# State-space stage: dt products of two sequences on two row parts of the array, one logarithm per channel pair, and a new order of the products

### Which function is being tuned?

```python
xz = x @ W_in                                  # x normalised, (8, 512, 128) @ (128, 512)
xs, z = split(xz, 2)                           # 256 channels each
xs = silu(conv3(xs))                           # three taps along the tokens, channel by channel
xp = xs @ W_xproj                              # 64 dt columns, 16 of B, 16 of C
dt = softplus(dt_lo @ W_dt + b_dt)             # (8, 512, 64) @ (64, 256)
decay = exp(-dt.mean(-1)); Bx = Bp * xs.mean(-1)[..., None]
h = h * decay + Bx; S = h.sum(-1)              # scan along the tokens
y = tile(Cp * S[..., None]); y = (y - mean) * rsqrt(var + 1e-5) * ln_g + ln_b
x = x + (y * silu(z)) @ W_out
```

### What does the change do?

The `wide` rows of odd sequences are put on partitions 64 to 127 instead of 0 to 63 (with a second copy of the dt weights there), and the dt products of two sequences are issued in turn on the two row parts. After the exponentials, VectorE computes (1 + e0) * e1 + e0 for the two channel halves (`prod_dve`), and ScalarE takes one logarithm over 512 elements of it instead of one over 1024; the first of the two steps of `g_dve` is kept. In the turns, the norm's transposes stand before `a_pe` on TensorE, `chz` stands behind the convolution on VectorE and the norm between its two halves, and the copy `a_act` stands one turn later on ScalarE. Four of the eight `d_pe` move ahead of the tail's `v_pe` and the fifth directly behind it, the first three in bank 7; three are left behind `state_pe`. The rows for `in8`, `mean8` and `u8` take six DMAs instead of three.

```diff
+                cols, rows = (slice(DTR, WW), P) if b % 2 else (slice(0, NW), NW)
                 for c in range(DC):
-                    last = nc.tensor.matmul(bank[4][0:NW, :], w_wide[:, c, :], xs[b % 2][c], start=(c == 0), stop=(c == DC - 1))
+                    last = nc.tensor.matmul(bank[4][0:rows, :], w_wide[:, c, cols], xs[b % 2][c], start=(c == 0), stop=(c == DC - 1))
                 last.then_inc(s["wide_ps"], 1)
...
-            def dt_pe(b):
-                if b >= 3:
-                    nc.tensor.wait_ge(s["abs_act"], DC * (b - 2))
-                elif b == 0:
+            def dt_pe(k):
+
+                if k == 0:
                     nc.tensor.wait_ge(s["xs_sb"], DC * B)
-                elif b == 1:
                     nc.tensor.wait_ge(s["z_act"], DC * B)
-                else:
+                    nc.tensor.wait_ge(s["wide_sb"], 2)
+                elif k == 1:
                     nc.tensor.wait_ge(s["wide_sb"], B)
                     nc.tensor.wait_ge(s["a_sb"], B - 1)
-                need(nc.tensor, s["wide_sb"], b + 1)
+                    nc.tensor.wait_ge(s["abs_act"], DC)
+                else:
+                    nc.tensor.wait_ge(s["abs_act"], DC * (2 * k - 1))
                 for c in range(DC):
-                    last = nc.tensor.matmul(bank[2 * (b % 3) + c][:], w_dt[:, c * P:(c + 1) * P], wide[0:DTR, b, :], start=True, stop=True)
-                last.then_inc(s["dt_ps"], 1)
+                    for f in range(2):
+                        b, rows = 2 * k + f, slice(f * DTR, (f + 1) * DTR)
+                        done = nc.tensor.matmul(bank[2 * (b % 3) + c][:], w_dt[rows, c * P:(c + 1) * P], wide[rows, b, :], start=True, stop=True)
+                        if c == DC - 1:
+                            done.then_inc(s["dt_ps"], 1)
...
             def v_pe():
 
                 nc.tensor.wait_ge(s["dve_step"], DVE_AT["squares"])
                 nc.tensor.wait_ge(s["a_sb"], B)
-                nc.tensor.wait_ge(xnT_ready, f0 + B)
...
+            D_BANK = (7, 7, 7, 4, 5, 0, 1, 2)
 
             def d_pe(b):
 
-                if b < 6:
-                    nc.tensor.wait_ge(s["abs_act"], DC * (6 + b // 2))
-                elif b == 6:
-                    nc.tensor.wait_ge(s["dve_step"], DVE_AT["v_tok"])
+                if b == 0:
+                    nc.tensor.wait_ge(xnT_ready, f0 + B)
+                elif b < 3:
+                    nc.tensor.wait_ge(s["x_gate"], b)
                 else:
-                    nc.tensor.wait_ge(s["x_gate"], 1)
+                    nc.tensor.wait_ge(s["abs_act"], DC * (6 + (b - 3) // 2))
                 for i in range(TILES):
...
-                nc.scalar.wait_ge(s["e_sb"], b + 1)
-                nc.scalar.activation(e_all[:, b, :, :], e_all[:, b, :, :], ACT.Ln, bias=1.0).then_inc(s["ln"], 1)
+                nc.scalar.wait_ge(s["abs_sum"], E_AT[("prod", b)])
+                nc.scalar.activation(e_all[:, b, 0, :], e_all[:, b, 0, :], ACT.Ln, bias=1.0).then_inc(s["ln"], 1)
 
...
 
+            def prod_dve(v, b):
+
+                v.wait_ge(s["e_sb"], b + 1)
+                slot["chain"](nc.vector.scalar_tensor_tensor(out=e_all[:, b, 1, :], in0=e_all[:, b, 0, :], scalar=1.0, in1=e_all[:, b, 1, :],
...
+                                                             op0=ALU.add, op1=ALU.mult))
+                nc.vector.tensor_tensor(e_all[:, b, 0, :], e_all[:, b, 0, :], e_all[:, b, 1, :], ALU.add).then_inc(s["abs_sum"], 1)
+
             def g_dve(v, b):
 
                 v.wait_ge(s["ln"], b + 1)
-                slot["chain"](nc.vector.scalar_tensor_tensor(out=abs_sum[:, b, :], in0=abs_sum[:, b, :], scalar=0.5, in1=e_all[:, b, 0, :],
-                                                             op0=ALU.mult, op1=ALU.add))
-                nc.vector.tensor_tensor(abs_sum[:, b, :], abs_sum[:, b, :], e_all[:, b, 1, :], ALU.add).then_inc(s["g"], 1)
...
                     if b > 0:
                         wide_pe(b - 1)
+                    if b + 1 < B:
+                        norm_pe(f0 + b + 1)
                     if b > 1:
                         a_pe(b - 2)
-                    if b + 1 < B:
-                        norm_pe(f0 + b + 1)
                 dt_pe(0)
-                dt_pe(1)
                 wide_pe(B - 1)
                 a_pe(B - 2)
-                for b in range(2, 5):
-                    dt_pe(b)
+                dt_pe(1)
+                d_pe(0)
+                dt_pe(2)
                 a_pe(B - 1)
-                for b in range(5, B):
-                    dt_pe(b)
+                d_pe(1)
+                dt_pe(3)
+                d_pe(2)
+                d_pe(3)
                 v_pe()
-                d_pe(0)
-                d_pe(1)
+                d_pe(4)
                 for b in range(B):
                     mean_pe(b)
-                    if b == 2:
-                        d_pe(2)
-                d_pe(3)
                 state_pe()
-                for b in range(4, B):
+                for b in range(5, B):
                     d_pe(b)
 
             def scalar(c):
...
                     if b + 1 < B:
                         xn_act(b + 1)
+                    if b > 2:
+                        a_act(b - 3)
                     z_act(b)
                     if b > 0:
                         wide_act(b - 1)
-                    if b > 1:
-                        a_act(b - 2)
                     if b + 1 < B:
                         norm_act(f0 + b + 1, (b + 1) % 2)
                 abs_act(0)
                 xs_act(B - 1)
                 abs_act(1)
+                a_act(B - 3)
                 wide_act(B - 1)
                 exp_act(0)
                 a_act(B - 2)
...
-                    if b == 3:
+                    if b == 4:
                         a_act(B - 1)
                 for b in range(B):
                     ln_act(b)
...
                 w_bar_dve(v)
                 for b in range(B):
+                    conv_dve(v, b, 0)
+                    if b == 0:
+                        w_wide_dve(v)
+                    if b + 2 < B:
+                        norm_a(v, f0 + b + 2, b + 2)
+                    conv_dve(v, b, 1)
+                    if b == 1:
+                        w_gate_dve(v)
                     if b > 1:
                         chz_dve(v, b - 2)
-                    for c in range(DC):
-                        conv_dve(v, b, c)
-                    if b == 0:
-                        w_wide_dve(v)
+                chz_dve(v, B - 2)
+                for b in range(B + 2):
+                    if b > 1:
+                        prod_dve(v, b - 2)
+                    if b < B:
+                        abs_dve(v, b)
+                    if b == 3:
+                        chz_dve(v, B - 1)
+                        gate_dve(v, 0)
+                    if b == 5:
+                        gate_dve(v, 1)
+                    if b == 6:
+                        squares_dve(v)
+                    if b == 7:
+                        gate_dve(v, 2)
+                gate_dve(v, 3)
+                for b in range(B):
+                    g_dve(v, b)
                     if b == 1:
-                        w_gate_dve(v)
-                    if b + 2 < B:
-                        norm_a(v, f0 + b + 2, b + 2)
-                chz_dve(v, B - 2)
-                abs_dve(v, 0)
-                abs_dve(v, 1)
-                chz_dve(v, B - 1)
-                for b in range(2, B):
-                    abs_dve(v, b)
-                    if b == 5:
-                        squares_dve(v)
-                v_tok_dve(v)
-                gate_dve(v, 0)
-                g_dve(v, 0)
-                gate_dve(v, 1)
-                for b in range(1, B):
-                    g_dve(v, b)
-                gate_dve(v, 2)
+                        v_tok_dve(v)
                 scan_dve(v)
-                gate_dve(v, 3)
+                gate_dve(v, 4)
                 spread_dve(v)
```

More of the change, by code:

```diff
@@ L33 @@
 NVEC = 50
-N_ROWS, N_WEIGHTS = 9, 26
+N_ROWS, N_WEIGHTS = 9, 27
 HB = T // 2
@@ L99, in build @@
         w_x = sb("w_x", [P, DC, DTR + 2 * DS + 1])
-        w_dt = sb("w_dt", [DTR, DI])
+        w_dt = sb("w_dt", [P, DI])
         w_out = sb("w_out", [P, DC, E])
@@ L376, in load_weights @@
                 (w_x[:, :, 0:DTR + 2 * DS], a["L1_attn_W_xproj"].rearrange("(c p) n -> p c n", p=P)),
-                (w_dt[:], a["L1_attn_W_dt"]),
+                (w_dt[0:DTR, :], a["L1_attn_W_dt"]), (w_dt[DTR:P, :], a["L1_attn_W_dt"]),
                 (w_out[:], a["L1_attn_W_out"].rearrange("(c p) o -> p c o", p=P))]
@@ L2692, in ssm_phase @@
             C0, SUM_B, MEAN, U = DTR, DTR + DS, DTR + DS + 1, DTR + DS + 2
-            NW = U + 1
+            NW, WW = U + 1, P + DTR
+            low = lambda b, row: row - DTR * (b % 2)
+            STEPS_E = [w for b in range(B + 2) for w in ([("prod", b - 2)] if b > 1 else []) + ([("abs", b)] if b < B else [])]
```

(89 more changed lines are left out.)

### What did one profiled run look like?

How to read it: one execution, slowest core, us unless ns; L and a number is a source line. 1 busy time by engine, 2 the same in 40 slices (tenths; PEclk the granted TensorE clock), 3 DMA queues, 4 the chain that set the end, 5 groups by cost and what they waited for, 6 DMA issues and landing times.

```text
span 1429.9 us, 22504 instructions
## 1 busy us (share of the span) xinstructions
PE 1245.5 (87%) x7168; PEld 788.6 (55%) x7168; DVE 1118.6 (78%) x2379; ACT 880.5 (62%) x1535; POOL 509.3 (36%) x760
## 2 busy tenths in 40 slices
PE   6767999678999889898799989899998889889998
PEld 5557898312322223222378989666665445656665
DVE  6855978789999999898477989778786564777785
ACT  5855777358888768887688777433442667233442
POOL 6771346543543433511651346423510210210100
PEclk9988999789999999999799999899999997999999
DMA  7635697522222212210345556553622110154434
GB/s 261 137 99 186 229 339 278 165 70 74 83 68 69 86 46 72 94 35 2 133 177 176 207 198 217 121 118 83 141 66 54 25 34 10 33 118 90 102 78 118
DMA packets 116528, 167.88 MB, mean 117 GB/s; under 512 B 18868, under 2 KB 63380, under 8 KB 115388
## 3 DMA queue, kind: packets, MB, share of 16 engines
q1 hardware_dynamic: 109244, 151.76, 36.2%
q0 software_dynamic: 7168, 14.69, 3.5%
HBM read 80.66 MB, written 45.09 MB: 88 GB/s over the span
## 4 chain that ended last, share of the span: by engine, by line
PE 47%; DVE 25%; issue 8%; ACT 7%; DMA 7%; POOL 3%; SPq 2%; DVEq 0%; ACTq 0%; POOLq 0%
PE bank L1655 6%; DVE shared L2274 6%; PE bank L2352 5%; PE pair L1567 3%; PE pair L1569 3%; PE pair L1568 3%; PE pair L940 3%; PE pair L2334 3%; DMA shared<-p_coef_rows 3%; PE pair L942 3%; PE pair L941 3%; DVE shared L1022 3%; PE pair L2266 3%; ACT shared L2342 2%; DMA shared<-shared 2%
## 5 line engine op out<-in xcount | busy, mean ns | idle before, releaser
L2274 DVE TENSOR_REDUCE shared<-pair 128x2 f32<-128x1024 f32 x256 | 309.8, 1217 | 34.6 <-PE pair L2266 31.5
L2342 ACT ACTIVATE shared<-pair 128x1024 f32<-128x1024 f32 x256 | 260.5, 1021 | 48.3 <-PE pair L2334 46.6
L940 PE MATMUL pair<-shared 128*128 128x256 f32 (+1 forms) x704 | 227.4, 323 | 15.2 <-DMA shared<-shared 4.9
L942 PE MATMUL pair<-shared 128*128 128x256 f32 (+1 forms) x704 | 216.7, 308 | 0.0
L941 PE MATMUL pair<-shared 128*128 128x256 f32 (+1 forms) x704 | 216.4, 307 | 0.0
L1022 DVE TENSOR_TENSOR shared<-shared 128x512 fp32r<-128x512 f32 x208 | 155.0, 754 | 68.9 <-ACT shared L1012 65.9
L1622 ACT ACTIVATE shared<-pair 128x512 f32<-128x512 f32 x144 | 85.5, 595 | 181.1 <-PE pair L1569 179.4
L1567 PE MATMUL pair<-shared 128*128 128x512 f32 x288 | 154.2, 536 | 5.1 <-DVE shared L1577 5.1
L1006 ACT ACTIVATE shared<-pair,shared 128x256 f32<-128x256 f32 x288 | 121.3, 476 | 53.4 <-PE pair L942 47.1
L940 PEld LDWEIGHTS pair<-shared 128*128 128x128 f32 x704 | 136.7, 194 | 24.8 <-issue 9.3
L1322 POOL CAST shared<-shared 128x1024 fp32r x72 | 82.1, 1142 | 174.0 <-PE pair L942 155.5
(11 more groups left out here) (382 smaller groups left out, 2190.8 us busy)
## 6 DMA issues: line engine op xcount, KB each, us to landing
shared<-shared SPq DMA_DIRECT2D x144, 256.0 KB
shared<-p_coef_rows SPq DMA_DIRECT2D x64, 512.0 KB, 8.3
shared<-xs_rows SPq DMA_DIRECT2D x36, 256.0 KB, 3.1
ys_rows<-shared SPq DMA_DIRECT2D x36, 256.0 KB
w_keep<-shared SPq DMA_DIRECT2D x8, 1024.0 KB, 5.4
shared<-w_keep SPq DMA_DIRECT2D x16, 512.0 KB
shared<-p_q_parts SPq DMA_DIRECT2D x64, 96.0 KB, 2.3
shared<-p_k_parts SPq DMA_DIRECT2D x64, 96.0 KB, 2.4
```

The lines of the kernel that those rows point to most:

```text
L940: nc.tensor.matmul(out_bank, w_hi, x_hi, start=start, stop=False)
L942: return nc.tensor.matmul(out_bank, w_lo, x_hi, start=False, stop=stop)
L2274: nc.vector.tensor_reduce(mneg[:, i, 2 * c:2 * c + 2], pair_of("max", b, m)[:], AX_X, ALU.max, negate=True).then_inc(s["mx_read"], 1)
L2342: nc.scalar.activation(probs[st % 2][:, 2 * p:2 * p + 2, :], pair_of("exp", b, 2 * st + p)[:], ACT.Exp, scale=scale).then_inc(s["exp_done" ...
```

### What were the times without the change?

| what | value |
|---|---|
| median of three executions | 1428.91 us |
| the profiled execution, its own time | 1431.66 us |
| its span, by the profile | 1429.9 us |
| mean granted clock of TensorE | 0.955 |
| busy over the span: TensorE, VectorE, ScalarE, GpSimd | 87%, 78%, 62%, 36% |
| stretch 1103.0 to 1173.5 us (the turns): TensorE, VectorE, ScalarE busy; granted clock | 57.75, 47.24, 45.67 us; 0.98 |
| stretch 1173.5 to 1203.7 us (dt products): the same | 27.94, 9.42, 20.68 us; 0.80 |
| stretch 1203.7 to 1210.0 us: the same | 6.30, 2.27, 6.27 us; 0.58 |
| stretch 1210.0 to 1226.0 us (log, mean, scan): the same | 14.34, 13.04, 6.18 us; 1.00 |

### What happened to the run time?

The edit cost 0.51% of the run time.

The kernel after the change takes 1433.06 us (median of 20 executions, 1426.65 to 1438.84), the kernel before, over 20 executions, 1425.70 us (1419.34 to 1433.39). The ratio is 1.0051, with a 95% interval of 1.0031 to 1.0070: about 7 us slower. The profiled execution after took 1435.81 us (span 1434.1, mean granted clock 0.951). The profiled one of before (1431.66 us) lies 6 us above its kernel's median, so the 4.2 us between the two spans are less than what the timed executions show.

The account below looks back on a forecast made before the run. It took a ring through all engines to bound the turns, and ScalarE, then log, sums and channel means, the tail. +5.5 us at the tail's start and about -7.5 in it gave -2, up to 1 more behind: 1426.5 us, 1417 to 1435.

Parts of the forecast that it names:

- the ring: Eight turns: a_pe and the next turn's products wait for chz, last on VectorE; 10.6 us a turn, 9.3 without norm.
- the first dt product comes 5.5 us later: End of the turns: first dt products, behind a_pe, start at 1179 instead of 1173.5 us.
- The five terms: One turn: 1.75 us to the first copy, 4.0 convolution, 1.4 norm, 1.25 chz, 2.1 a_pe, given as 10.6.
- the tail gives back about 7.5 us: Tail: about -7.5 us after a start 5.5 later; last mean near 1219 us, against 1221.05.
- 40 us for the tail: Tail: from the first dt products at 1179 us to the last channel mean near 1219.
- The 7 us for the means: Tail: eight channel means take 7 us, after the third gate, v_pe and the fifth d_pe.
- up to 1 us more is gained behind the tail: Behind the tail: one d_pe fewer stands ahead of the next expert part, up to 1 us gained.
- the two row parts overlap fully: Tail: two dt products of about 0.38 us take 0.39 together, so dt costs 7 instead of 14 us of TensorE.
- it would hardly shorten the way: Tail: cheaper dt hardly speeds the last exponential, bound by ScalarE's abs and exp behind the late start; about 1208, against 1205.
- the clock might fall over the channel means: Tail: half speed over the means adds up to 7 us, 1434; slower by over 0.3% had chance 0.23.
- The price of the turns: Turns: the longer turns put the start of the tail 5.5 us later.
- the credit of the tail: Tail: about 7.5 us saved by the halved log, single sum and earlier means.

### Why was the prediction wrong?

The main cause of the slowdown is the new order of the eight turns. In it VectorE makes a sequence's gated product (the repeated C rows times silu(z)) last in its turn, behind both halves of the convolution; TensorE's product with W_out waits for that, and the next turn's input products stand behind it in TensorE's list, whose copies start the next convolution. This ring took 54.0 and 52.6 us for five turns in two profiles, against 48.5 and 48.9 before. With the old order of the turns put back and the new tail kept, the kernel took 1425.68 us, the same as before (ratio 1.0007, 0.9982 to 1.0032), against 1433.06 with the new order. With only that product on VectorE put back ahead of the convolution it took 1420.40 us, and with the W_out product one turn later, which opens the ring, 1411.88 us.

Point by point:

- *That the ring lengthens a turn to 10.6 us and the first dt product comes 5.5 us later.* Right in mechanism and nearly in size. The five terms it was added up from make 10.5 us, not 10.6, and an undisturbed turn took 10.5 us (1142.23 to 1152.71). From turn 2 to the first dt product the kernel needed 55.6 and 56.1 us before, 62.9 and 61.5 after, so 5.4 to 7.3 more. Both figures of after hold falls of the clock in the turns, the larger two and the smaller one, where before it stood at 1.00 throughout: in the first profile a W_out product ran at a granted clock of 0.54 after an idle time of 2.91 us, at the lower of the two levels (1.2 GHz) for most of it, and took 3.5 us instead of 2.0.
- *That the tail gives back about 7.5 us.* This is the step that failed; it made a slowdown into a forecast of 2 us gained. In the profiles the tail went from 47.6 us to 44.7 and 43.1, so it gave 2.9 and 4.5. With the tail's change alone the timed executions show no gain (ratio 1.0007), and their interval allows at most 2.6 us. The forecast had 40 us for the tail, from the first dt product at 1179 to the last mean at 1219; the second profile is 3.1 us longer. The product of silu(z) with W_out that stands ahead of the means took 3.7 us instead of 2 (granted clock 0.50), the largest of the terms that were sized too small, and 3.5 to 3.8 us in each of the five profiles in which it stands there. The eight means took 7.6 instead of 7. The third update of the residual by such a product (the gate), which the products behind it wait for, came with what follows it 0.7 us late, after short waits for VectorE's sums and the last dt products. The first profile adds 1.6 us, all at the last sequence's product for the dt rows, which ran at half speed (3.53 us against 1.96). The 7 us for the means were also less than the row that the forecast took them from, which has 7.7 us busy; 7.0 us were reached only with the W_out product one turn later, at a granted clock of 1.00. Even the two shortest tails measured, 41.5 us with the gated product first and with the W_out product later, gave 6.1 us and not 7.5, and in both the product ahead of the means took 3.5 us.
- *That up to 1 us more is gained behind the tail, with one product fewer there.* Nothing was: from the last mean to the first transposes of the next expert part it took 10.5 us before and 10.6 after, in two profiles each.
- *That the two row parts overlap fully and the dt products cost half.* Right: eight dt instructions, two sequences at a time, took 1.99 us, where eight took 3.70 one after the other. That it would hardly shorten the way is borne out, though no run has this change alone: the last exponential ended 31.6 us after the first dt product before, 31.0 and 29.4 after. The Trainium skill, in "TensorEngine Tiling (Array Packing)", section "Key Properties", says that different tiles can load and multiply in parallel; this trace agrees, with these two numbers.
- *That the clock might fall over the channel means and make it slower (1434 us).* The measured time is near that number, but not by that way alone: the means ran in 7.7 us, nearly full speed, and it was the product just ahead of them that ran at half speed. When that product was moved behind the means, the low clock (0.50 from 1212.1 to 1216.0 us) met the first means, 9.1 us for eight, and no change in the time can be seen (ratio 1.0048 against 1.0051).

The price of the turns was seen and the credit of the tail was overdrawn: the forecast laid a new tail with every piece at full clock against an old tail that had been measured at a granted clock of 0.82. After the change it was 0.89 and 0.92: the low stretches became shorter with the work taken out, but did not go, and met other instructions.

On the clock, the Trainium skill says in "TensorE: Matmul & The Clock Gate", section "HAM oscillation — how this bites in real kernels", that a wait between bursts of products can make the next burst start at half rate. This trace agrees for the held product (2.91 us idle, then 0.54), but not each time: the same product after the same 2.91 us one turn later took 2.02 us. And before the change the clock fell to 0.52 over 10.6 us in which TensorE was busy without a gap.

What stays open: where all of the 7.4 us are. The profiles show 0.9 to 4.4 us of them between turn 2 and the last mean. The tail is 2.9 to 4.5 us shorter in every pair of profiles, yet alone it shows no gain in the timed executions. The whole stage narrows this gap: from its first input product to the first transposes of the next part it took 129.6 and 130.1 us before, 134.0 and 131.0 after, and 127.6 with the old turns and the new tail, so that kernel's stage was only 2.0 and 2.5 us shorter, which the interval of its ratio allows. Everything outside the stage took 1300.3 and 1299.7 us before, 1300.1 and 1298.0 after, 1294.4 with the old turns, 1296.4 with the gated product first, 1300.2 with the W_out product later and 1300.1 with the one product moved behind the means: a spread of 6 us without an order by kernel, so a difference between two whole spans says little here. Profiles are of single executions, and executions of one kernel spread over 14 us; among kernels that have the new tail, profiles and times agree better: with the old turns, the gated product first and the W_out product later the stage is 5.0, 12.7 and 21.3 us shorter than the mean of the two profiles of after, and the medians are 7.4, 12.7 and 21.2 us lower (with the one product moved behind the means, 2.7 and 0.4). A part of the loss that lies outside the stage, or an old stage that is shorter in other executions, would both fit, and no run tells them apart. One more sign is on record: an execution's time goes with its mean granted clock. Among 20 executions of the kernel after, the ten fastest had 0.957 in the mean and the ten slowest 0.952; over 29 executions of the kernel before the mean was 0.957, over the 20 after 0.955. So some of the loss may be clock lost anywhere in the program, but that is not shown. Nor were the parts of the new tail (row parts, single logarithm, products moved ahead) ever timed one by one.

### What carries over to other kernels?

Before moving an operation behind others on one engine, follow who waits for it and what stands behind the waiter in its own list: here a wait of 6.5 us for copies was taken out of VectorE's turn, and a closed ring through TensorE's list put in its place, 10.5 us a turn where TensorE has 7.4 us of work. Where the consumer can take the operand of the turn before, it costs a buffer or nothing (both buffers were there) and opens the ring. Count a gain in a stretch that ran at a low clock at that clock, not at full clock, and call it a gain only when the part alone has been timed.

### What did the runs show of the hardware that was not expected?

- The clock fell at one place of the new tail in every profile and at others only in some. In all six profiles of kernels with this tail TensorE waited 2.12 us for the third update of the residual; each time the clock fell to 0.50 within 2.5 us of the end of that wait, and in the five where the fifth product of silu(z) stands ahead of the means it took 3.5 to 3.8 us instead of 2. The product of the last sequence for the dt rows, after the same 2.43 us of idle time, took 3.53 us in one profile of after and 1.96 in the other.
- In the turns without a gap (TensorE busy 35.46 of 36.19 us) the granted clock stayed at 1.00, while the tail before fell to 0.52 with TensorE busy throughout 10.6 us; full occupation alone does not bring the fall. Idle times of 0.72, 0.26 and 1.28 us stood ahead of that fall, each of them shorter than the 2.91 us that were followed by full speed in one turn of the kernel after. Most products in the low stretch were of another kind too (64 rows of the array), so what brings the fall stays open.
